# A four-layer graph network on one core: the first layer's edge softmax rewritten as forward and reversed scans, with reordered block copies and head-by-head attention columns

## The chip, the cores and the metric

The kernel runs on one core of a Trainium2 chip. The metric is the device time of one execution in microseconds (us). The engines are named as the profile names them: PE (TensorE; PEld is its weight load), DVE (VectorE), ACT (ScalarE), POOL (GpSimd) and SP (SyncE, which here only issues transfers). DMA is the core's 16 transfer engines. A name such as DVEq or SPq is an engine's queue, in which it issues DMAs or signals.

## What is computed

The graph has 3,125 nodes with 64 features and 100,000 edges. The edges are sorted by target node (`dst`), so the edges of one target are a contiguous segment of the edge list. Four layers follow one another, each on a layer norm with relu of `x`, each added to `x`. Layer 0 is the one whose softmax the change rewrites:

```python
h = jnp.maximum(_layernorm(x, axis=-1), 0.0)
x = x + L0(h, src, dst, edge_type)
...
z = jnp.concatenate([h[src], h[dst], emb_rel[etype]], axis=1)
e = jax.nn.leaky_relu(z @ attn_w1 @ attn_w2, negative_slope=0.01)[:, 0]
m = jax.ops.segment_max(e, dst, num_segments=N)
ex = jnp.exp(e - m[dst])
denom = jax.ops.segment_sum(ex, dst, num_segments=N)
a = ex / denom[dst]
agg = jax.ops.segment_sum(a[:, None] * hs, dst, num_segments=N)
```

Layer 1 sends messages without attention, layer 2 averages over two hops with edge weights, and layer 3 is an attention layer with 8 heads (a softmax per head over the same segments), followed by a feed-forward block and two layer norms.

## The kernel before

Every engine has a program of its own, written out by hand in one block per engine; they meet at semaphores (`S["name"]`). Nothing schedules the work but the order of each program. An edge vector lies in SBUF as 128 rows of 784 columns, so that a scan along a row runs over 784 neighbouring edges, and a carry goes from row to row.

What the program does up to the end of layer 0, in order of time:

- **Inputs and histogram** (0 to 300 us). Edges are loaded, and flags are made that say whether an edge has the same target as the one before it (`notst`, and `negst` for the maximum). PE counts edges per target. From this come each node's first edge (`start_i`), its last edge and its degree.
- **Gathers of the source rows**. POOL issues 784 indirect DMAs of 128 rows each (`tiles`, L617 to L624), eight to a chunk, 98 chunks. SP writes each chunk to DRAM (`stash`, L514 to L519). Chunks 0 to 17 go first, then the 16 dense rows of POOL (L655), then the rest.
- **Look loop** (343 to 663 us). For 196 chunks of 512 edges, DVE makes one-hot rows (L1551, L1552, L1558) and PE multiplies (`look_hit`, `look_sum_up`, L1039 to L1051); the result is the score of each edge without its target's term.
- **Dense blocks** (690 to 1311 us). 25 blocks of 125 targets, each in 7 parts of up to 6 windows of edges. PE multiplies one-hot rows (`part_products`, L1075 to L1086), ACT copies counts from PSUM to SBUF (`counts_part`, L776 to L788), DVE adds weights (`weights_part`, L1596 to L1604) and makes the next part's one-hot rows (`part_hots`, L1584 to L1594). A block ends in two stores by ACT's queue (`store`, L790 to L804). Layers 1 and 2 read these blocks later.
- **Softmax of layer 0** (`softmax(0, 1, 0.01)`, L1756 to L1818). DVE scans forward for the maximum; SP writes the scan to DRAM; POOL gathers each node's last value with 25 indirect DMAs (`from_segments`, L633 to L637); DVE makes a pair per node; POOL scatters it to each node's first edge with 25 indirect DMAs (`to_segments`, L641 to L645); SP loads the result, and DVE spreads it over the segment with a scan. The same four steps follow for the sum. SP's side is `softmax_dmas` (L529 to L540). Window tables (`window_tables`, L1696 to L1747) and the targets of the steps (`step_targets`, L1749 to L1754) are made in between; POOL gathers rows of `d_dst` and of the alphas with `block_rows` (L627 to L630). Each scan over a row is two passes with a carry between them: PE transposes the row ends, DVE scans 128 of them, and PE transposes back (`scan_all`, L1655 to L1680; `chain`, L1118 to L1125).
- **Steps** (1579 to 1920 us). In 816 steps DVE makes a row of weighted one-hots (L1824), and PE multiplies it with 128 gathered rows (`l0_steps`, L964 to L985). The rows are reloaded from the stash by ACT's queue, the first 14 slots ahead of time (`reload`, L731 to L737).

Two other places are touched. In layer 3, DVE multiplies one-hots by the alphas of 8 heads (`step_marks`, L1924 to L1935), with the heads as the inner index of a column; PE then takes each head's columns at a step of 8 (post loop, L1271 to L1289).

Of the kernel before, what the change touches and what calls it, by code (L numbers as in the profile page):

```python
# [44 lines left out]
def gnn_four_layers(  # L45
# [66 lines left out]
    with ctx:  # L112
# [22 lines left out]
        d_max0, d_sum0 = dram("d_max0", (EP, 1)), dram("d_sum0", (EP, 1))  # L135
        d_max3, d_sum3 = dram("d_max3", (EP, H)), dram("d_sum3", (EP, H))
        d_fa0, d_fb0 = dram("d_fa0", (EP, 2)), dram("d_fb0", (EP, 1))
# [67 lines left out]
        dst_i, prev_i, src_i = (ints[:, j * C:(j + 1) * C] for j in range(3))  # L205
# [6 lines left out]
        notst = over(P, C)  # L212
        negst = over(P, C)
        cf_sum = sb("cf_sum", [2 * H, P])
        cf_max = sb("cf_max", [2 * H, P])
        chain_in = sb("chain_in", [P, 2 * H])
# [4 lines left out]
        cnt = sb("cnt", [P, 1])  # L221
# [15 lines left out]
        zrow = qa[:, 0:C]  # L237
        srow_i = qa[:, 4 * C:4 * C + KP].bitcast(I32)
# [185 lines left out]

        D_UNITS = -(-3 * DG // PERB)
# [45 lines left out]
        def _(sp):  # L471
# [9 lines left out]
            edge_loads(dst_i, dst1)  # L481
            edge_loads(w_lin, wt1)
            sp.dma_start(prev_i[0:1, 1:C], dst1[0:1, 0:C - 1]).then_inc(S["edges_in"], 16)
            sp.dma_start(prev_i[1:FULL, :], dst1[0, C - 1:FULL * C - 1].rearrange("(p c) -> p c", c=C)).then_inc(S["edges_in"], 16)
            sp.dma_start(prev_i[FULL:P, 0:REST + 1], dst1[0:1, FULL * C - 1:E]).then_inc(S["edges_in"], 16)
# [43 lines left out]
            def softmax_dmas(turn, nh, lin, d_max, d_sum, d_fa, d_fb, d_al):  # L529
                w = nh * C  # L530
                sp.wait_ge(S["scan_ready"], 2 * turn + 1)
                sp.dma_start(d_max.rearrange("(p c) k -> p (c k)", p=P), lin).then_inc(S["scan_out"], 16)
                sp.wait_ge(S["fill_out"], 16 * NB * (2 * turn + 1))
                sp.dma_start(big[:, 0:2 * w], d_fa.rearrange("(p c) k -> p (c k)", p=P)).then_inc(S["fill_in"], 16)
                sp.wait_ge(S["scan_ready"], 2 * turn + 2)
                sp.dma_start(d_sum.rearrange("(p c) k -> p (c k)", p=P), big[:, 0:w]).then_inc(S["scan_out"], 16)
                sp.wait_ge(S["fill_out"], 16 * NB * (2 * turn + 2))
                sp.dma_start(big[:, w:2 * w], d_fb.rearrange("(p c) k -> p (c k)", p=P)).then_inc(S["fill_in"], 16)
                sp.wait_ge(S["alpha_ready"], turn + 1)
                sp.dma_start(d_al.rearrange("(p c) k -> p (c k)", p=P), qa[:, 0:w]).then_inc(S["alpha_out"], 16)  # L540

            softmax_dmas(0, 1, big[:, 0:C], d_max0, d_sum0, d_fa0, d_fb0, d_al0)
# [32 lines left out]
        def _(pool):  # L575

            nc.gpsimd.memset(dst_i[:, :], E)
            nc.gpsimd.memset(prev_i[:, :], E)
# [72 lines left out]
            tiles(0, d_h0, 0, 18)  # L651
            pool.wait_ge(S["k5_ready"], 1)
# [31 lines left out]
            pool.wait_ge(S["nmx_ready"], 2)  # L684
            pool.wait_ge(S["scan_out"], 16 * 3)
            from_segments(d_max3, nmx, H)
            tiles(1, d_h3, 42, 43)
            pool.wait_ge(S["fill_ready"], 3)
            to_segments(d_fa3, 2 * H)
            tiles(1, d_h3, 43, 52)  # L690
            pool.wait_ge(S["scan_out"], 16 * 4)
            from_segments(d_sum3, nden, H)
            tiles(1, d_h3, 52, 53)
            pool.wait_ge(S["fill_ready"], 4)
# [12 lines left out]
        def _(act):  # L707
# [33 lines left out]

            act.wait_ge(S["codes_out"], 16 * 4)
# [16 lines left out]
            act.wait_ge(S["fills_zero"], 16 * (2 + 1 + 2 * H + H))  # L759
# [11 lines left out]
            act.wait_ge(S["idx_ready"], 1)  # L771
# [177 lines left out]
        def _(pe):  # L949
# [1050 lines left out]
```

## Time and profile before

| what | us |
|---|---|
| median of 3 runs (4228.86 to 4248.32) | 4232.51 |
| the profiled execution's own time | 4223.88 |
| its span | 4222.2 |
| POOL's last gather of layer 0 issued at | 1352.91 |
| alphas written (SP's DMA issued) at | 1559.25 |
| first step of layer 0 at | 1579.19 |

The profiled execution is one of its own, 8.6 us below the median of the runs. Its span starts with the first instruction, and all positions in this text count from there. PE is busy for 68% of the span, DVE for 58%, POOL for 49%, ACT for 15%. In the view by slices, the TensorE clock is granted at about half of full speed (0.5) over most of the span. A row of the timeline gives start, duration, engine, line, operation, and in brackets the idle time of the engine just before, with what ended it.

### The profile page before, as it was taken

The numbers are of one execution on the slowest core, as the hardware profiler recorded it, in microseconds if no ns is written. First come the engines' busy times: TensorE is split into PE (matmuls) and PEld (weight loads), VectorE is DVE, ScalarE is ACT, GpSimd is POOL, SyncE is SP. The second block draws the span as 40 slices with busy tenths as digits, with TensorE's granted clock in tenths as the row PEclk, the third lists the DMA queues.
The fourth block names the chain that finished last, engine by engine and source line by source line (L and its number), as shares of the span: only waits on it lengthen the run. The fifth ranks groups of instructions, "written<-read, shape, count | busy, mean of one in ns | idle before, by whom it ended". The sixth has DMA issues, their size and how long they took to land.

```text
span 4222.2 us, 46013 instructions
## 1 busy us (share of the span) xinstructions
PE 2882.8 (68%) x14094; PEld 2259.2 (54%) x14095; DVE 2443.9 (58%) x4262; ACT 627.8 (15%) x759; POOL 2050.8 (49%) x1842
## 2 busy tenths in 40 slices
PE   2976997777773009997989975777400318998994
PEld 2971124677662009997973335666400008998943
DVE  5778998788776108883010018999908454554513
ACT  0000003555552000001430001222100011000011
POOL 2766777777776660000000008777178787776000
PEclk9555555555555555556989988999855555555565
DMA  3224553767766122221548741111021143343000
GB/s 116 97 64 106 143 135 97 171 172 179 170 165 169 17 63 71 81 60 46 184 152 304 259 160 41 53 50 51 24 59 65 47 154 98 101 118 100 1 1 8
DMA packets 247224, 437.87 MB, mean 104 GB/s; under 512 B 140317, under 2 KB 142216, under 8 KB 233527
## 3 DMA queue, kind: packets, MB, share of 16 engines
q10 hardware_dynamic: 126289, 182.23, 15.5%
q1 hardware_dynamic: 61350, 193.14, 12.6%
q0 software_dynamic: 59456, 60.88, 7.7%
q8 instruction: 69, 1.13, 0.1%
q14 instruction: 60, 0.49, 0.0%
HBM read 277.64 MB, written 158.23 MB: 103 GB/s over the span
## 4 chain that ended last, share of the span: by engine, by line
PE 35%; POOL 26%; issue 13%; DVE 12%; DMA 10%; ACT 1%; DVEq 0%; POOLq 0%; SPq 0%; ACTq 0%
POOL ring L624 21%; PE PS L984 8%; PE PS L1186 6%; DMA ring<-d_h,idx_lin 5%; PE PS L1021 4%; PE PS L1157 3%; DMA d_stash<-ring 3%; PE PS L1221 2%; DVE big L1898 2%; PE PS L1288 2%; PE PS L1268 2%; PE PS L1165 2%; PE PS L1211 2%; DVE big L1678 2%; DVE big L1892 1%
## 5 line engine op out<-in xcount | busy, mean ns | idle before, releaser
L624 POOL DMA_INDIRECT ring<-d_h,idx_lin x1568 | 1737.8, 1108 | 1571.3 <-DMA d_h<-Hn 1025.6
L1083 PE MATMUL PS<-qa 128*125 128x150 bf16 x1050 | 416.1, 396 | 157.6 <-DVE big L1601 66.6
L1268 PEld LDWEIGHTS PS<-arena,s_ring 128*128 128x128 f32 x1968 | 440.1, 331 | 8.2
L1268 PE MATMUL PS<-arena,s_ring 128*128 x1968 | 432.1, 414 | 0.0
L1085 PE MATMUL PS<-qa 128*125 128x150 bf16 x1050 | 401.0, 382 | 0.0
L1083 PEld LDWEIGHTS PS<-qa 128*125 128x125 bf16 x1050 | 262.8, 250 | 191.5 <-issue 185.2
L984 PE MATMUL PS<-arena,s_ring 128*125 x1632 | 336.9, 410 | 1.9 <-DVE s_ring L1824 1.9
L984 PEld LDWEIGHTS PS<-arena,s_ring 128*125 128x125 f32 x1632 | 336.2, 326 | 2.9 <-issue 2.9
L1122 PE MATMUL PS<-ident,ends 128*1 128x128 f32 (+3 forms) x8 | 3.0, 375 | 480.7 <-DVEq L1321 480.7
L1824 DVE TENSOR_SCALAR s_ring<-iota_row,arena 128x125 f32<-128x125 f32 x816 | 277.8, 345 | 76.4 <-ACT arena L728 20.1
L1186 PE MATMUL PS<-big,arena 125*64 125x500 f32 (+1 forms) x700 | 267.9, 545 | 25.7 <-DVEq L1321 25.7
L1085 PEld LDWEIGHTS PS<-qa 128*125 128x125 bf16 x1050 | 264.8, 252 | 0.0
L1122 PEld LDWEIGHTS PS<-ident,ends 128*1 128x1 f32 (+3 forms) x8 | 0.7, 82 | 484.0 <-DVEq L1321 399.1
L1221 PE MATMUL PS<-big,arena 125*128 125x200 bf16 x2352 | 235.9, 250 | 0.4 <-ACT arena L885 0.4
L1211 PE MATMUL PS<-big 128*125 128x128 bf16 x784 | 132.9, 293 | 148.6 <-DVE big L1892 125.6
L1948 DVE TENSOR_TENSOR big<-big,PS 128x512 f32 x123 | 84.6, 688 | 229.3 <-PE PS L1268 229.3
L1221 PEld LDWEIGHTS PS<-big,arena 125*128 125x128 bf16 x2352 | 211.8, 103 | 0.9 <-issue 0.6
L1211 PEld LDWEIGHTS PS<-big 128*125 128x125 bf16 x784 | 106.2, 209 | 194.1 <-DVE big L1892 170.7
L1904 DVE TENSOR_REDUCE qa<-big 128x800 f32 x196 | 193.2, 986 | 28.3
L1186 PEld LDWEIGHTS PS<-big,arena 125*64 125x64 f32 x700 | 93.6, 138 | 199.9 <-issue 173.8
L1898 DVE TENSOR_TENSOR big<-PS,big 128x800 f32<-128x800 f32 x196 | 192.5, 982 | 2.9 <-PE PS L1221 2.7
L784 ACT ACTIVATE big<-PS 125x900 f32<-125x900 f32 (+1 forms) x91 | 165.3, 1846 | 166.7 <-PE PS L1085 131.3
(422 smaller groups left out, 4572.4 us busy)
## 6 DMA issues: line engine op xcount, KB each, us to landing
big<-d_wgt SPq DMA_DIRECT2D x50, 1562.5 KB, 7.0
d_stash<-ring SPq DMA_DIRECT2D x196, 256.0 KB
arena<-d_stash ACTq DMA_DIRECT2D x196, 256.0 KB, 2.8
big<-d_cnt SPq DMA_DIRECT2D x25, 1562.5 KB, 6.5
ring<-d_h,idx_lin POOLq DMA_INDIRECT x1568
d_cnt<-big ACTq DMA_DIRECT2D x13, 1562.5 KB
d_wgt<-big ACTq DMA_DIRECT2D x13, 1562.5 KB
d_cnt<-arena ACTq DMA_DIRECT2D x12, 1562.5 KB
```

The costliest lines, as they stand in the source:

```text
L624: pool.indirect_dma_start(ring[:, HALF * h + s, :], None, table, bass.IndirectOffsetOnAxis(ap=idx_lin[:, CH * i + s:CH * i + s + 1], axis= ...
L984: nc.tensor.matmul(PS[0:NP, bass.ds(to[s], D)], s_ring[:, (j * CH + s) % RING, 0:NP], arena[:, bass.ds(at[s], D)], start=False, stop=False ...
L1021: mm = nc.tensor.matmul(bank(7, NP, 4 * NB), free(s_bf[:, 0:1], [[HALF, NP]], h * W * HALF + s_), free(h_bf[:, 0:1], [[HW * HALF, 4], [HAL ...
L1083: nc.tensor.matmul(bank(3 * half + s // 2, NP, 2 * CW, at), lhs, hot_step(half, s, W, 2 * CW), start=(s % 2 == 0), stop=False, skip_group_ ...
L1085: mm = nc.tensor.matmul(bank(3 * half + s // 2, NP, 2 * CW, at + CW), lhs, hot_step(half, s, W + 2 * CW, 2 * CW), start=False, stop=False, ...
L1186: mm = nc.tensor.matmul(bank(g, D, n), T1[:, hi, :], blk_in[:, slot_no, GW * g:GW * g + n], start=(hi == 0), stop=(hi == NB - 1))
L1211: mm = nc.tensor.matmul(bank(4 + j, NP, P, s * P), free(look_hot[:, 0:1], [[CB, NP]], j * CB * W + s), ident_bf, start=True, stop=True)
L1221: mm = nc.tensor.matmul(bank(2 * j, P, HN, s * (BANK // 2)), look_t[0:NP, j, s * P:(s + 1) * P], src_parts[:, r * HN:(r + 1) * HN], start= ...
L1268: mm = nc.tensor.matmul(PS[:, bass.ds(place[s] + j % SUMS * BANK, D)], marks[:, j % 2, s, :], arena[:, bass.ds(at[s], D)], start=False, st ...
L1824: v_.tensor_scalar(s_ring[:, k % RING, 0:NP], iota_row[:, 0:NP], dstl[:, k:k + 1], alpha0[:, k:k + 1], ALU.is_equal, ALU.mult).then_inc(S[ ...
L1898: v_.tensor_tensor(picked.rearrange("p (s h k) -> p s h k", s=CB, h=H), free(PS[:, 0:1], [[BANK // 2, CB], [NB, H], [1, NB]], 2 * j * BANK ...
L1904: v_.tensor_reduce(qa[:, bass.ds(CB * H * g, CB * H)], picked.rearrange("p (s k) -> p s k", k=NB), AX_X, ALU.add).then_inc(S["look_sum"], 1)
```

## The change

**Softmax of layer 0.** The target's term is now scattered by POOL to each node's first edge early, straight from `nfl` (25 indirect DMAs behind chunk 17), and loaded by SP ahead of the stash of chunk 18 into `fa0`. `softmax0` then works on DVE alone, with PE for the carries and ACT for the exponential: a forward fill of the term, a forward maximum, a reversed maximum (which gives every edge its segment's maximum), subtract, exponential, a forward sum, a reversed fill with the segment's total, a reciprocal over all edges and a multiply. The four passages through DRAM with their 100 indirect DMAs are gone, with `d_max0`, `d_sum0` and `d_fb0`. The reversed scans need a flag row that is one column longer (`notst`, `negst` padded to 792 columns) and carries in the other direction (`cb_sum`, `cb_max`).

**Order of the work.** `window_tables` moves into the look loop, ahead of chunk 25, with its matmul and transpose on PE at the same place. The writing and reading of `d_start` on ACT's queue moves ahead of the code loads. POOL's `block_rows` of `d_dst` moves between chunks 39 and 40. ACT's reload of the first 14 slots moves from ahead of the exponential to behind the targets' rows. DVE no longer waits for the last stores of the blocks ahead of the softmax.

**Block copies.** `counts_part` and `weights_part` now go through a part with the 18 targets of a stretch innermost: they write runs of 18 neighbouring f32 in SBUF and read PSUM at a step of 25 f32 (100 bytes). Before, they read PSUM in order and wrote SBUF at a step of 125 f32 (500 bytes). ACT's copy of a part becomes two copies of 450 elements instead of one of 900.

**Layer 3.** The marks of a step have the head as the outer index and the 16 targets as the inner one; the post loop reads runs of 16 columns instead of a step of 8.

**Inputs.** The targets are loaded one column wider, so that the flags of the next edge come from the same tile; 13 loads instead of 15.

```diff
-            for d in (d_fa0, d_fb0, d_fa3, d_fb3):
+            for d in (d_fa0, d_fa3, d_fb3):
...
+                    if turn == 0 and i == 18:
+                        sp.wait_ge(S["fill_out"], 16 * NB)
+                        sp.wait_ge(S["codes_out"], 16 * 4)
+                        sp.dma_start(fa0, d_fa0.rearrange("(p c) k -> p (c k)", p=P)).then_inc(S["fill_in"], 16)
...
-            softmax_dmas(0, 1, big[:, 0:C], d_max0, d_sum0, d_fa0, d_fb0, d_al0)
+            sp.wait_ge(S["alpha_ready"], 1)
+            sp.dma_start(d_al0.rearrange("(p c) k -> p (c k)", p=P), qa[:, 0:C]).then_inc(S["alpha_out"], 16)
...
             tiles(0, d_h0, 0, 18)
+            pool.wait_ge(S["idx_ready"], 1)
+            pool.wait_ge(S["fills_zero"], 16 * (1 + 2 * H + H))
+            for b in range(NB):
+                pool.indirect_dma_start(d_fa0, bass.IndirectOffsetOnAxis(ap=start_i[:, b:b + 1], axis=0), nfl[:, 1, b:b + 1], None,
+                                        bounds_check=EP - 1, oob_is_err=False).then_inc(S["fill_out"], 16)
...
-            tiles(0, d_h0, 18, NCH)
-
-            pool.wait_ge(S["idx_ready"], 1)
-            pool.wait_ge(S["fills_zero"], 16 * (2 + 1 + 2 * H + H))
-            pool.wait_ge(S["nmx_ready"], 1)
-            pool.wait_ge(S["scan_out"], 16)
-            from_segments(d_max0, nmx, 1)
-            pool.wait_ge(S["fill_ready"], 1)
-            to_segments(d_fa0, 2)
+            tiles(0, d_h0, 18, 40)
             pool.wait_ge(S["k16_ready"], 1)
             pool.wait_ge(S["dst_out"], 16)
+            pool.wait_ge(S["codes_out"], 16 * 4)
             block_rows(d_dst, dstl, "drow0_in")
-            pool.wait_ge(S["scan_out"], 32)
-            from_segments(d_sum0, nden, 1)
-            pool.wait_ge(S["fill_ready"], 2)
-            to_segments(d_fb0, 1)
+            tiles(0, d_h0, 40, NCH)
...
-                last = nc.scalar.activation(free(blk[:, 0:1], [[N, 2], [1, n * WN], [NP, NB]], p * QB * WN),
-                                            free(PS[0:NP, 0:1], [[CW, 2], [BANK // 2, n], [1, CW]], half * 3 * BANK), ACT.Copy)
+                for q in range(2):
+                    last = nc.scalar.activation(free(blk[:, 0:1], [[NP, NB], [WN, n], [1, WN]], q * N + p * QB * WN),
+                                                free(PS[0:NP, 0:1], [[1, NB], [BANK // 2, n], [NB, WN]], half * 3 * BANK + q * CW), ACT.Copy)
...
-            for c in range(L0_SLOTS):
-                reload(0, c, L0_SLOTS, "agg_mm", 0)
-            act.wait_ge(S["exp_in"], 1)
-            nc.scalar.activation(qa[:, 0:C], qa[:, 0:C], ACT.Exp).then_inc(S["exp_done"], 1)
             act.wait_ge(S["k16_sb"], 1)
...
+            act.wait_ge(S["exp_in"], 1)
+            nc.scalar.activation(qa[:, 0:C], qa[:, 0:C], ACT.Exp).then_inc(S["exp_done"], 1)
             step_rows(dstl, 0)
+            for c in range(L0_SLOTS):
+                reload(0, c, L0_SLOTS, "agg_mm", 0)
...
             for j in range(LCHUNKS + 1):
+                if j == TABLES_AT + 1:
+                    window_tables()
...
-            v.wait_ge(S["blk_out0"], 32 * (NB // 2 + 2))
-            v.wait_ge(S["blk_out1"], 32 * (NB // 2 + 1))
...
+            def scan_one(buf, out_buf, flags, cf, ops, neutral, back=0):
+
+                def turned(t, n, first=0):
+                    return bass.AP(t.tensor, t.offset + first + n - 1, [list(t.ap[0]), [-1, n]]) if back else t[:, first:first + n]
...
+            def softmax0():
...
+                scan_one(fa0, b0, notst, cf_sum, SUMOP, 0.0)
+                go(v_.tensor_tensor(q, q, b0, ALU.add))
+                go(v_.scalar_tensor_tensor(q, q, 0.01, q, ALU.mult, ALU.max))
+                scan_one(q, b1, negst, cf_max, MAXOP, -BIG)
+                scan_one(b1, b2, negst, cb_max, MAXOP, -BIG, 1)
+                go(v_.tensor_tensor(q, q, b2, ALU.subtract))
+                mark("exp_in")
+                step_targets()
+                v.wait_ge(S["exp_done"], 1)
+                scan_one(q, b1, notst, cf_sum, SUMOP, 0.0)
+                scan_one(b1, b2, notst, cb_sum, FILLOP, 0.0, 1)
+                go(v_.reciprocal(b0, b2))
+                go(v_.tensor_tensor(q, q, b0, ALU.mult))
+                mark("alpha_ready")
...
-                    n = min(N, PG * TW16 * g) - PG * TW16 * (g - 1)
+                    n = (min(NW16, PG * g) - PG * (g - 1)) * TW16
...
-                                              free(arena[0:D, 0:1], [[H, n]], AT0 + (g - 1) % 2 * PG * P + h),
+                                              free(arena[0:D, 0:1], [[P, n // TW16], [1, TW16]], AT0 + (g - 1) % 2 * PG * P + h * TW16),
```

The order of POOL's program before, from the first tiles of layer 0 to the rows of the alphas (`ring` are the gathered source rows, `d_dense` the dense rows, `nmx` and `nden` a node's maximum and sum, `d_fa` and `d_fb` the segments' first edges):

```order
L624 DMA ring<-d_h,idx_lin 128x64 x144
L655 DMA big<-d_dense,tk_i 128x384 x16
L624 DMA ring<-d_h,idx_lin 128x64 x640
L637 DMA nmx<-d_max,last_i 125x1 x25
L645 DMA d_fa<-nfill,start_i 100352x2 x25
L630 DMA arena<-d_dst,tk_i 128x128 x7
L637 DMA nden<-d_sum,last_i 125x1 x25
L645 DMA d_fb<-nfill,start_i 100352x1 x25
L630 DMA arena<-d_al,tk_i 128x128 x7
```

The same stretch of the changed program:

```order
L620 DMA ring<-d_h,idx_lin 128x64 x144
L651 DMA d_fa<-nfl,start_i 100352x1 x25
L656 DMA big<-d_dense,tk_i 128x384 x16
L620 DMA ring<-d_h,idx_lin 128x64 x176
L626 DMA arena<-d_dst,tk_i 128x128 x7
L620 DMA ring<-d_h,idx_lin 128x64 x464
L626 DMA arena<-d_al,tk_i 128x128 x7
```

The four groups of 25 indirect DMAs between the last tiles and the alphas are gone. One group of 25 stands behind chunk 17 (144 tiles), and the seven rows of `d_dst` stand among the tiles.

The changed program of DVE in the look loop, at chunk 25 (the rows with `s_ring` are the loop's one-hots, those with `big` are the first of `window_tables`, which is 112 rows long):

```order
L1604 TENSOR_SCALAR s_ring<-qa,tk 125x512
L1605 TENSOR_SCALAR s_ring<-qa,tk 100x512
L1611 SCALAR_TENSOR_TENSOR s_ring<-qa,mix_id,PS 81x512
L1546 COPY big<-PS 128x196
L1547 MEMSET big 128x1
L1553 TENSOR_SCALAR big<-big 128x196
L1554 TENSOR_TENSOR big<-big 128x196
L1555 CAST big<-big 128x196
L1556 CAST big<-big 128x196
```

The tables stand inside the loop, and its next one-hots come behind them.

DVE's program before, from the end of the blocks (the scan for the maximum, then the tables, whose first two rows stand at the end):

```order
L1763 MEMSET nmx 125x200
L1764 MEMSET nden 125x200
L1665 SCALAR_TENSOR_TENSOR big<-arena,qa 128x784
L1668 COPY ends<-big 128x1
L1672 MEMSET carry_row 1x1
L1673 SCALAR_TENSOR_TENSOR carry_row<-cf_max,PS 1x128
L1676 COPY carry<-PS 128x1
L1678 SCALAR_TENSOR_TENSOR big<-arena,carry,qa 128x784
L1700 COPY big<-PS 128x196
L1701 MEMSET big 128x1
```

And the changed one at the same place (`b0` to `b2` are parts of `big`; the scan of the target's term, the add and the leaky relu):

```order
L1739 SCALAR_TENSOR_TENSOR big<-arena,qa 128x784
L1740 COPY ends<-big 128x1
L1745 MEMSET carry_row 1x1
L1746 SCALAR_TENSOR_TENSOR carry_row<-cf_sum,PS 1x128
L1749 COPY carry<-PS 128x1
L1750 SCALAR_TENSOR_TENSOR big<-arena,carry,qa 128x784
L1760 TENSOR_TENSOR qa<-qa,big 128x784
L1761 SCALAR_TENSOR_TENSOR qa<-qa 128x784
```

The tables and the two memsets are gone from here, and a scan pair of the target's term stands ahead of the maximum.

## Rows read from the trace of the kernel before

**Rows 1.** Windows of the span by stage: busy time (instructions) of PE, PEld, DVE, ACT, POOL; clock; DMA.

```profile
370.00:660.00 290.00, 260.77 (x535) 56.98 (x534) 264.64 (x535) 0.00 (x0) 229.32 (x186) 0.50 0.53 137
...
765.00:1311.00 546.00, 408.87 (x1886) 378.18 (x1885) 429.17 (x776) 283.61 (x176) 397.04 (x355) 0.50 0.72 172
...
1311.00:1357.00 46.00, 0.83 (x3) 0.25 (x2) 24.26 (x80) 1.28 (x1) 31.19 (x32) 0.50 0.76 195
...
1357.00:1560.00 203.00, 4.05 (x14) 2.23 (x14) 35.75 (x97) 1.94 (x3) 130.69 (x107) 0.50 0.10 15
...
1591.00:1920.00 329.00, 328.66 (x1566) 328.47 (x1565) 266.32 (x771) 1.28 (x1) 0.00 (x0) 0.50 0.23 68
```

**Rows 2.** Timeline of POOL: start, duration, instruction, idle time before it and its releaser.

```profile
341.01 0.94 POOL L655 DMA_INDIRECT big<-d_dense,tk_i  x1 [41.05 <-DVEq L1321]
...
1352.91 0.94 POOL L624 DMA_INDIRECT ring<-d_h,idx_lin  x1 [0.30 <-issue]
...
1561.84 1.00 POOL L630 DMA_INDIRECT arena<-d_al,tk_i  x1 [13.74 <-DMA d_al<-qa]
```

**Rows 3.** Timeline of SP's queue at the start and the end of the softmax.

```profile
1357.31 0.43 SPq L532 DMA_DIRECT2D d_max<-big  x1
...
1559.25 0.32 SPq L540 DMA_DIRECT2D d_al<-qa  x1
```

**Rows 4.** Timeline of DVE from the last block to the first step.

```profile
1329.15 0.23 DVE L1763 MEMSET nmx<- 125x200 f32 x1 [17.94 <-DMA d_wgt<-big]
...
1329.89 1.79 DVE L1665 TENSOR_TENSOR_SCAN big<-arena,qa 128x784 f32<-128x784 f32 x1 [0.18 <-DVE nden L1764]
...
1335.57 0.36 DVE L1700 COPY big<-PS 128x196 f32<-128x196 f32 x1
...
1370.38 0.28 DVE L1746 CAST eq<-PS 30x128 int32<-30x128 f32 x1 [0.57 <-PE PS L1131]
...
1455.81 0.98 DVE L1791 TENSOR_TENSOR qa<-qa,big 128x784 f32<-128x784 f32 x1
...
1466.11 2.22 DVE L1753 TENSOR_SCALAR arena<-arena,k 128x128 f32<-128x128 f32 x7
...
1579.19 20.82 DVE L1824 TENSOR_SCALAR s_ring<-iota_row,arena 128x125 f32<-128x125 f32 x70 [20.05 <-ACT arena L728]
```

**Rows 5.** Timeline of DVE: the first instruction of two parts, two parts apart.

```profile
1290.18 0.38 DVE L1589 TENSOR_TENSOR qa<-qa,big 128x450 bf16<-128x450 bf16 x1
...
1296.01 0.45 DVE L1589 TENSOR_TENSOR qa<-qa,big 128x450 bf16<-128x450 bf16 x1
```

**Rows 6.** Groups of instructions by line and shape: count, busy us, mean ns, idle before.

```profile
L784 ACT ACTIVATE big<-PS 125x900 f32<-125x900 f32 x78 | 144.4, 1886 | 148.0 <-PE PS L1085 112.6 <-DMA d_wgt<-big 35.4
...
L1601 DVE TENSOR_TENSOR big<-big,PS 125x450 f32<-125x450 f32 x78 | 78.1, 1001 | 6.9 <-ACT big L784 6.9
...
L844 ACT ACTIVATE big<-PS 125x500 f32<-125x500 f32 x150 | 83.2, 590 | 119.4 <-PE PS L1165 119.4
...
L1948 DVE TENSOR_TENSOR big<-big,PS 128x512 f32 x123 | 84.6, 688 | 229.3 <-PE PS L1268 229.3
...
L1347 DVE RECIPROCAL st<-st 125x25 f32<-125x25 f32 x7 | 2.2, 313 | 2.6 <-ACT st L711 2.6
...
L1288 PE MATMUL PS<-arena,watt 64*64 64x256 f32 x192 | 90.9, 639 | 0.0
...
L1288 PE MATMUL PS<-arena,watt 64*64 64x53 f32 x16 | 1.9, 292 | 0.0
```

**Rows 7.** Timeline of DVE behind the histogram: two small reads of PSUM.

```profile
288.17 0.19 DVE L1475 COPY deg<-PS 125x25 f32<-125x25 f32 x1 [0.17 <-DVE arena L1467]
...
288.39 0.24 DVE L1476 TENSOR_REDUCE norm<-PS 125x25 f32<-125x75 f32 x1
```

**Rows 8.** Timeline of ACT's queue ahead of the dense blocks.

```profile
679.99 0.27 ACTq L772 DMA_DIRECT2D d_start<-nfl  x1
...
689.62 0.88 ACTq L774 DMA_DIRECT2D eq<-d_start  x1
```

More of the change, by code:

```diff
@@ L204, in gnn_four_layers @@
         ints = big[:, 0:3 * C].bitcast(I32)
-        dst_i, prev_i, src_i = (ints[:, j * C:(j + 1) * C] for j in range(3))
+        dst_i, prev_i, src_i = ints[:, 0:C + 1], ints[:, C + 1:C + 2], ints[:, 2 * C:3 * C]
         ety_i = big[:, 3 * C:4 * C].bitcast(I32)
@@ L237, in gnn_four_layers @@
         zrow = qa[:, 0:C]
+        fa0 = qa[:, 9 * C - 16:10 * C - 16]
+        assert 10 * C - 16 <= K16 * H and C + 3 * DP <= 9 * C - 16
         srow_i = qa[:, 4 * C:4 * C + KP].bitcast(I32)
@@ L1058, in _ @@
                     look_sum_up(j - 1)
+                if j == TABLES_AT:
+                    pe.wait_ge(S["r16_in"], 16)
+                    nc.tensor.matmul(bank(7, P, NW16), ones[0:1, :], r16_f, start=True, stop=True).then_inc(S["r16_tr"], 1)
+                    pe.wait_ge(S["k16_ready"], 1)
+                    nc.tensor.transpose(bank(4, TABS, P), tab_f[:], ident[:]).then_inc(S["k16_tr"], 1)
             look_sum_up(LCHUNKS - 1)
@@ L1116, in _, with chain @@
             chains = [0]
-            def chain(w):
+            def chain(w, back=0):
                 n = chains[0]
@@ L1123, in chain @@
                 pe.wait_ge(S["carry_in"], n + 1)
-                nc.tensor.transpose(bank(6, P, w), carry_row[0:w, 0:P], ident[0:w, 0:w]).then_inc(S["carry_tr"], 1)
+                nc.tensor.transpose(bank(6, P, w), carry_row[0:w, back:back + P], ident[0:w, 0:w]).then_inc(S["carry_tr"], 1)
                 chains[0] += 1
-            pe.wait_ge(S["r16_in"], 16)
-            nc.tensor.matmul(bank(0, P, NW16), ones[0:1, :], r16_f, start=True, stop=True).then_inc(S["r16_tr"], 1)
             chain(1)
-            pe.wait_ge(S["k16_ready"], 1)
-            nc.tensor.transpose(bank(0, TABS, P), tab_f[:], ident[:]).then_inc(S["k16_tr"], 1)
-            for w in (2, 1):
-                chain(w)
+            chain(1)
+            chain(1, 1)
             pe.wait_ge(S["drow0_ready"], 1)
@@ L1136, in _ @@
             chain(1)
+            chain(1, 1)
             pe.wait_ge(S["rows_in"], 16 * KG)
@@ L1677, in scan_all @@
                 for j in range(w):
[L1678 removed]
+                    go(v_.tensor_tensor_scan(col(out_buf, j, w), flags[:, 0:C], col(buf, j, w), carry[:, j:j + 1], op0[0], op0[1]), False)
                 chains[0] += 1
[L1681 removed]
+            MAXOP, SUMOP, FILLOP = (ALU.add, ALU.max), (ALU.mult, ALU.add), (ALU.mult, ALU.max)
@@ new lines, in softmax0 @@
+            def softmax0():
+                q = qa[:, 0:C]
+                b0, b1, b2 = (big[:, 2 * N + j * C:2 * N + (j + 1) * C] for j in range(3))
+                v.wait_ge(S["score_in"], 16)
+                v.wait_ge(S["fill_in"], 16)
+                scan_one(fa0, b0, notst, cf_sum, SUMOP, 0.0)
[12 more added lines that the diff above has]
+                mark("alpha_ready")
@@ L1754, in step_targets, with softmax3 @@
                 mark("drow0_ready")
-            def softmax(turn, nh, slope):
+            def softmax3(nh, slope):
                 w = nh * C
@@ L1818, in softmax @@
                 mark("alpha_ready")
-            softmax(0, 1, 0.01)
+            softmax0()
             v.wait_ge(S["rows_sb"], R_SB)
@@ L1917, in _ @@
             v.wait_ge(S["look_sum"], LOOK_GROUPS + 1)
-            softmax(1, H, 0.2)
+            softmax3(H, 0.2)
             v.wait_ge(S["rows_sb"], R_SB + AL_UNITS)
```

276 lines of the change are left out of this document (134 added, 142 removed).

## The prediction

> **What bounds the kernel now.** I read the view of windows by stage first, then the timelines of POOL and SP around the softmax of layer 0, then DVE's. The windows [rows 1] show where an engine is full and where none is. In the look loop (370 to 660 us) PE and DVE are both busy for 90% of the time; in the dense blocks (765 to 1311) no engine is, but ACT, DVE and PE hand parts to each other; in the steps (1591 to 1920) PE is busy 328.66 of 329 us. The stretch from 1357 to 1560 is different: in 203 us PE works 4.05, DVE 35.75 and ACT 1.94 us, DMA is busy for a tenth, and only POOL works, 130.69 us on 107 indirect DMAs. That is 1.22 us each, and with the 0.30 us between two that POOL's own row shows [rows 2] some 1.5 us. The rest of the stretch is one engine handing to the next through DRAM.
>
> So the softmax is a chain of round trips behind POOL's last gather (1352.91, [rows 2]): SP issues the store of the maxima at 1357.31 and that of the alphas at 1559.25 [rows 3], 201.9 us later. From there to the first step at 1579.19 [rows 4] is 19.9 us, which the change leaves alone (store, POOL's seven row gathers from 1561.84 [rows 2], transposes). The gathers themselves are ready only at 1357, so a softmax without POOL can end no earlier than they do unless POOL gets faster.
>
> **The change, part by part.** After it, the alphas are stored at the later of two times: (a) when SP has issued the last stash, (b) when DVE has the alphas.
>
> (a) POOL's path. Before: 1357.3. Seven gathers of `d_dst` are added among the tiles, at the pitch of 290 us / 186 = 1.56 us of that stretch [rows 1]: +10.9. The 25 scatters are put where POOL waits 41.05 us for the dense rows' table [rows 2]; at 1.5 us they take 38, so 0. SP loads their result ahead of the stash of chunk 18; POOL reaches that chunk's tiles only behind the dense rows, past 341 + 16 x 1.25 = 361, so that load holds up nothing. While DVE makes the tables, POOL can run at its undisturbed pitch of 0.94 + 0.30 = 1.24 [rows 2] instead of 1.56, for 35 us: between 0 and 35 x (1 - 1.24/1.56) = 7 us won; I take 4. POOL's wait for the tables costs nothing: they are made at look chunk 25 of 196, long before its gather chunk 40. Result: **1357.3 + 10.9 - 4 = 1364**.
>
> (b) DVE's path.
> - Before, the last block is ready at 1329.15 - 17.94 = 1311.2; the 17.94 us are the wait for its store [rows 4], which the change drops for DVE.
> - The tables take 1335.57 to 1370.66 = 35.1 us [rows 4]. Before, they lie beside POOL's gathers at no cost. Now they stand in the look loop, where DVE is full: **+35.1**, and 1.5 for filling PE and DVE again. Their input must be there: the writing and reading of `d_start` took 9.6 us between issues on ACT's queue [rows 8], and is moved ahead of the code loads. It needs the histogram's end (288.6 [rows 7] and a few small instructions); POOL's table, behind which the loop starts, is ready at 341 [rows 2]. Some 50 us of room hide it.
> - The block copies. Two parts take 1296.01 - 1290.18 = 5.83 us [rows 5], of which one ACT copy is 1.89 and one DVE add 1.00 [rows 6], and 2.94 are products and hand-offs. With SBUF in order, rows of other lines price them: 590 ns for 500 elements on ACT, so 0.53 for 450 and 1.06 for the two; 688 ns for 512 on DVE, so 0.60 for 450 [rows 6]. Two parts then take 4.60, 0.615 less per part, over 175 parts 108 us. But the stretch moves 546 us x 172 GB/s = 93.9 MB, and at the 195 GB/s of the stretch behind it [rows 1] that needs 482 us, 64 less. ACT already waits 35.4 us for stores of earlier blocks in one of the two buffers [rows 6]. Bounds: 0 (if the strided read of PSUM costs what the strided write of SBUF did) to -108. I take **-57**, near the transfers' bound.
> - The softmax itself. A scan pair with its carry takes 1335.57 - 1329.89 = 5.68 us [rows 4]; five make 28.4. Four elementwise passes at 0.98 [rows 4] make 3.9. A reciprocal over 784 columns: 313 ns for 25 columns against 190 ns for a copy of 25 [rows 6, 7] gives 784 x 4.9 ns = 3.9 above a start of 0.2, at most 784 x 313/25 = 9.8; I take 5. The exponential hides behind the step targets (2.22, [rows 4]). ACT may come to it a few us late, as it writes the tables behind the last store first (17.94 plus two transfers, against 20 us on DVE until the exponential is wanted): 2. Sum **41.5**. A reversed scan has no row before; at twice a forward pass its four passes would cost 4 x 1.8 = 7 more.
>
> (b) ends at 1311.2 + 36.6 - 57 + 41.5 = **1332**, and (a) at 1364 ends last, by 32 us. The alphas are stored 1559.25 - 1364 = **195 us** earlier.
>
> At nothing, with the cover: the reload of 14 x 256 KB = 3.7 MB, now behind the exponential, takes 19 us at 195 GB/s [rows 1] and has the 32 us of slack plus 19.9 to the first step; without the slack some of it would show. Layer 3's marks are made on DVE, which waits 229.3 us for PE there [rows 6]. The post loop's products: 256 columns take 639 ns and 53 take 292 [rows 6], 1.71 ns per column, so the fuller last group costs 16 x 11 x 1.71 ns = 0.3 us; that strided columns cost anything now isn't seen in these two rows, so I take no gain, with 10 of those 90.9 us as the bound. The inputs: two loads fewer, four small flag operations more at DVE's 0.2 us for narrow ones and 0.98 for wide ones: +1.5 (0 to 3).
>
> Sum against the profiled execution: 4223.9 - 195 + 1.5 = 4030. The median of the runs lies 8.6 above that execution, so **4039** for the median. A measurement of this kernel can tell about 0.5%, 21 us, from no change.
>
> **A rule against the copies.** The row that bears on strided PSUM is small: 75 elements read at a step of 100 bytes take 0.24 us, where 25 in order take 0.19 [rows 7]; 50 elements for 0.05 us is no penalty, though both are mostly start. The Trainium skill, page "Advanced Engine Details and Errata", section "Memory Cachelines", says that SBUF wants at least two hits on a line of 16 bytes, and that in PSUM, with lines of 8 bytes, every two consecutive elements should be contiguous for best throughput. Its first half agrees with the 1886 ns against 590 above; by its second half the new read loses what the new write wins, and the sum would be 4065, the first rival.
>
> **The rivals.**
>
> *1. The blocks don't get faster.* Strided reads of PSUM cost what strided writes of SBUF did. Then (b) ends at 1311.2 + 36.6 + 41.5 = 1389 and sets the end: 170 us won, own time 4055, median **4064**; with the parts 0.2 us slower each, 35 more, 4099. For it: every element of the new read lies 100 bytes from the last, and the two copies each have a start. Against it: the 0.24 us row.
>
> *2. POOL gets faster too.* POOL's mean gather is 397.04 / 355 = 1.12 us in the blocks and 31.19 / 32 = 0.97 once they have ended [rows 1]. If the long strided passes of DVE are what slows it, 355 x 0.15 = 53 us go, (a) falls to 1311, and (b) at 1332 to 1337 ends last: 224 us won, median about **4011**. Against it: the one-hots and adds remain, and the pitch behind the blocks, 46 / 32 = 1.44, is little under the 546 / 355 = 1.54 in them.
>
> *3. Slower than before.* A strided element of PSUM costs twice what a strided one of SBUF does: the copies of a part take 3.8 us on ACT and 2.0 on DVE, two parts take 8.7, 1.43 more per part, +251 us. The blocks end at 1311.2 + 36.6 + 251 = 1599, the alphas come at 1640, 81 later than now: own time 4306, median **4315**. It turns from gain to loss when the blocks end later than 1559 - 41.5 = 1517.5, +170 us, which is ACT's and DVE's copies of a part at 4.8 us together instead of 2.9. No row shows a factor like that; only that none shows a long strided read of PSUM at all leaves it open.
>
> That the change doesn't do what it says is hardly possible here: the 100 indirect DMAs are gone from POOL's order.
>
> **How the numbers follow.** Forecast 0.57, rival 1 0.23, rival 2 0.15, rival 3 0.05. The predicted time is the forecast's. The range takes in rival 2 with its bound (4009), and rival 1 with some of its slower parts (4088); above it lie its rest and rival 3. Faster by over 0.5% are the first three: 0.93 (the worst of rival 1 shades into rival 3, 0.02 for no change); slower 0.05.
>
> **What would show it.** Alphas stored near 1364, and the last stash issued just ahead of that; one copy of ACT at 0.5 to 0.6 us and DVE's add at about 0.6; the blocks ending near 1291 and `alpha_ready` work on DVE done by 1335; a hole of 35 us in the look loop's one-hots; the first step 20 us behind the alphas' store; 329 us of steps. The prediction is wrong if DVE's last multiply of the softmax, not the last stash, releases the store of the alphas, if ACT's copies stay at 0.9 us or more, if the first step waits for the reload instead of the alphas, or if a later layer changes by over 10 us.

## The result, and the profile after

The changed kernel takes 3956.06 us (median of 8 runs, 3947.22 to 3961.96) against 4231.75 for the kernel before beside it: a ratio of 0.9344, 95% interval 0.9329 to 0.9359. That is 276 us less, where the prediction said 194, and below the low end of its range, 4009. The profiled execution's span is 3952.3 us, 269.9 less than before.

The spans add up in four pieces. The store of the alphas comes at 1339.22 instead of 1559.25 [rows 3]: 220.0 us won, and the first step of layer 0 at 1359.16 instead of 1579.19 [rows 4], the same 220.0. The post loop of layer 3 begins at 3795.49 instead of 3999.79, so 15.7 us are given back in between. From the post loop's begin to the next stage it takes 70.9 us instead of 135.5: 64.6 won. The end brings another 1.0.

Timelines of the changed kernel (DVE, POOL, SP and PE; start, duration, engine, line):

```profile
392.25 0.36 DVE L1546 COPY big<-PS 128x196 f32<-128x196 f32 x1 [1.89 <-PE PS L1053]
...
427.50 0.48 DVE L1604 TENSOR_SCALAR s_ring<-qa,tk 125x512 bf16<-125x512 uint8 x1 [0.25 <-DVE eq L1592]
...
1298.55 0.94 POOL L620 DMA_INDIRECT ring<-d_h,idx_lin  x1 [0.30 <-issue]
...
1341.80 0.94 POOL L626 DMA_INDIRECT arena<-d_al,tk_i  x1 [42.31 <-DMA d_al<-qa]
...
1299.33 1.79 DVE L1739 TENSOR_TENSOR_SCAN big<-arena,qa 128x784 f32<-128x784 f32 x1 [0.38 <-DVE big L1682]
...
1333.05 5.05 DVE L1770 RECIPROCAL big<-big 128x784 f32<-128x784 f32 x1
...
1338.14 0.97 DVE L1771 TENSOR_TENSOR qa<-qa,big 128x784 f32<-128x784 f32 x1
...
1359.16 2.93 DVE L1847 TENSOR_SCALAR s_ring<-iota_row,arena 128x125 f32<-128x125 f32 x11 [20.05 <-ACT arena L719]
...
1339.22 0.32 SPq L538 DMA_DIRECT2D d_al<-qa  x1
...
3800.85 1.91 PE L1273 MATMUL PS<-ident,big 128*64 128x128 f32 x16 [1.74 <-DVEq L1315]
...
3802.69 3.67 PE L1282 MATMUL PS<-arena,watt 64*64 64x256 f32 x16
```

Here the reader sees the chain of layer 0. The tables stand in the look loop from 392 to 427. POOL issues its last gather at 1298.55 (1352.91 in [rows 2]) and then waits 42.31 us. DVE starts the scans at 1299.33, needs 5.05 us for the reciprocal, and ends with the multiply at 1338.14 + 0.97 = 1339.11; 0.11 us later SP stores the alphas. So DVE's path ends last, not the last stash, which is one of the signs of being wrong that the prediction names.

Windows of the changed kernel (busy time of PE, PEld, DVE, ACT, POOL; clock; DMA share and GB/s), for the blocks, the softmax, the steps of layer 0, the products of layer 1, and the post loop:

```profile
735.00:1299.00 564.00, 463.54 (x2152) 432.75 (x2152) 418.41 (x878) 174.00 (x375) 404.94 (x402) 0.50 0.77 182
...
1299.00:1339.00 40.00, 4.92 (x17) 2.64 (x17) 32.95 (x42) 3.23 (x4) 0.49 (x1) 0.50 0.71 187
...
1361.00:1703.00 342.00, 342.00 (x1631) 342.00 (x1630) 278.64 (x810) 1.28 (x1) 0.00 (x0) 0.50 0.22 66
...
1759.00:1977.00 218.00, 218.00 (x1886) 215.88 (x1886) 0.00 (x0) 93.68 (x198) 0.00 (x0) 0.96 0.45 162
...
3800.00:3862.00 62.00, 61.15 (x359) 41.66 (x360) 15.63 (x23) 16.58 (x35) 0.00 (x0) 1.00 0.00 1
```

Against [rows 1], the softmax's stretch has shrunk from 203 us with POOL at work to 40 us in which DVE is busy for 33. The steps of layer 0 are still PE's. The post loop has its TensorE clock at the upper level (1.00, 2.4 GHz) throughout. The kernel before, over its stretch of layer 1's products and over the post loop:

```profile
1975.00:2186.00 211.00, 211.00 (x1884) 208.93 (x1883) 0.00 (x0) 93.13 (x198) 0.00 (x0) 1.00 0.46 167
...
4005.00:4125.00 120.00, 119.85 (x354) 59.39 (x355) 15.02 (x22) 15.77 (x33) 0.00 (x0) 0.63 0.00 1
```

The post loop had a mean clock of 0.63 there, and layer 1's products had 1.00 where the changed kernel has 0.96: 211 us against 218.

Groups by line and shape of the changed kernel, which answer to [rows 6]:

```profile
L775 ACT ACTIVATE big<-PS 125x450 f32<-125x450 f32 x156 | 76.9, 559 | 192.8 <-PE PS L1082 134.2 <-DMA d_wgt<-big 58.6
...
L1654 DVE TENSOR_TENSOR big<-big,PS 125x450 f32<-125x450 f32 x78 | 48.0, 615 | 1.3 <-ACT big L775 1.3
...
L1282 PE MATMUL PS<-arena,watt 64*64 64x256 f32 x192 | 44.0, 379 | 0.0
...
L1282 PE MATMUL PS<-arena,watt 64*64 64x64 f32 x16 | 1.1, 218 | 0.0
```

ACT's copy of 450 takes 559 ns, two of them 1.12 us where one of 900 took 1.89. DVE's add takes 615 ns where it took 1001. A read of PSUM at a step of 100 bytes costs neither engine anything that shows: 1.24 ns per element on ACT against 1.18 for the 500 in order [rows 6], 1.37 on DVE against 1.34. The product of 256 columns, which the prediction took as unchanged, takes 379 ns instead of 639; part of that is the clock (1.00 against 0.63), as the first experiment shows.

### The profile page after: what moved, and what is told of

It reads as the page before. It is cut to its first block, busy times and chain, and to the rows that moved or that the text cites. A ratio compares the mean times of both kernels' runs of the same rounds, so it can differ in the third digit from the quotient of the medians.

```text
span 3952.3 us, 46035 instructions
## 1 busy us (share of the span) xinstructions
PE 2832.7 (72%) x14097; PEld 2256.0 (57%) x14098; DVE 2383.0 (60%) x4263; ACT 479.5 (12%) x934; POOL 1905.2 (48%) x1767
## 4 chain that ended last, share of the span: by engine, by line
PE 50%; DVE 18%; POOL 13%; issue 11%; DMA 6%; DVEq 1%; ACT 1%; ACTq 1%; SPq 0%; POOLq 0%
POOL ring L620 10%; PE PS L975 9%; PE PS L1180 7%; PE PS L1080 6%; PE PS L1082 5%; PE PS L1013 4%; PE PS L1151 4%; PE PS L1215 3%; DMA qa<-d_code 3%; DVE big L1921 3%; PE PS L1262 2%; DMA arena<-d_code 2%; PE PS L1159 2%; PE PS L1205 2%; DVE big L1915 1%
## 5 line engine op out<-in xcount | busy, mean ns | idle before, releaser
L620 POOL DMA_INDIRECT ring<-d_h,idx_lin x1568 | 1673.8, 1067 | 1577.1 <-DMA d_h<-Hn 1037.3
L1036 PE MATMUL PS<-s_ring,arena 125*81 125x512 bf16 x196 | 127.4, 650 | 80.3 <-DVE s_ring L1605 78.8
L1013 PE MATMUL PS<-s_ring 128*125 128x100 bf16 x784 | 180.1, 409 | 0.0
```

The lines of the kernel that those rows point to most:

```text
L620: pool.indirect_dma_start(ring[:, HALF * h + s, :], None, table, bass.IndirectOffsetOnAxis(ap=idx_lin[:, CH * i + s:CH * i + s + 1], axis= ...
L1013: mm = nc.tensor.matmul(bank(7, NP, 4 * NB), free(s_bf[:, 0:1], [[HALF, NP]], h * W * HALF + s_), free(h_bf[:, 0:1], [[HW * HALF, 4], [HAL ...
```

## The experiments

Eleven runs. Each names the median, and, but for a single run, the ratio to the kernel before on the same chip with its interval; the changed kernel's own ratio is 0.9344.

**Marks and post loop put back.**

```diff
-                                    free(eq_all[:, 0:1], [[TW16, CH], [0, H], [1, TW16]], j % 2 * CH * TW16),
-                                    free(qa[:, 0:1], [[H, CH], [1, H], [0, TW16]], j * CH * H), ALU.mult))
+                                    free(eq_all[:, 0:1], [[TW16, CH], [1, TW16], [0, H]], j % 2 * CH * TW16),
+                                    free(qa[:, 0:1], [[H, CH], [0, TW16], [1, H]], j * CH * H), ALU.mult))
...
-                                              free(arena[0:D, 0:1], [[P, n // TW16], [1, TW16]], AT0 + (g - 1) % 2 * PG * P + h * TW16),
+                                              free(arena[0:D, 0:1], [[H, n]], AT0 + (g - 1) % 2 * PG * P + h),
```

> The changed kernel with layer 3's marks and the post loop's read put back (head inner, step of 8). Theory 1 (the post loop's read step costs 65 us by itself, as 16 matmuls take 7.6 us against 3.67): about 3956 + 65 = 4021, and L1288's 16 matmuls at 7.55 whatever the granted clock. Rival (the clock granted in the post loop rose for another reason, such as where in the run it falls): within 10 us of 3956, the loop still at the upper clock level.

Measured 4017.59 us, ratio 0.9507 (0.9461 to 0.9552): 61 us above the changed kernel's median, 69 by the two ratios. PE's timeline in its post loop (16 transposes of 128x128 at L1273, 16 matmuls of 256 columns at L1282, which are two rows for each of the 8 heads):

```profile
3791.73 1.91 PE L1273 MATMUL PS<-ident,big 128*64 128x128 f32 x16 [1.74 <-DVEq L1315]
...
3793.57 7.55 PE L1282 MATMUL PS<-arena,watt 64*64 64x256 f32 x16
...
3821.90 3.62 PE L1273 MATMUL PS<-ident,big 128*64 128x128 f32 x16
```

The transposes take 1.91 us at the upper clock level and 3.62 at the lower; the matmuls beside either take 7.55 to 7.60. So at the upper level the read at a step of 32 bytes sets their time. The window over that loop has a mean clock of 0.67:

```profile
3790.00:3910.00 120.00, 118.27 (x357) 57.85 (x358) 16.38 (x24) 17.01 (x35) 0.00 (x0) 0.67 0.00 1
```

It is the same in the kernel before, where these transposes took a time between the two:

```profile
4070.38 2.93 PE L1279 MATMUL PS<-ident,big 128*64 128x128 f32 x16
...
4073.24 7.55 PE L1288 MATMUL PS<-arena,watt 64*64 64x256 f32 x16
...
4073.24:4080.79 7.55, 7.55 (x18) 2.48 (x18) 1.36 (x2) 1.07 (x2) 0.00 (x0) 0.90 0.00 0
...
4008.67:4016.27 7.60, 7.60 (x18) 3.17 (x18) 1.36 (x2) 1.07 (x2) 0.00 (x0) 0.50 0.01 2
```

The last two rows are windows over 16 strided matmuls each: 7.55 us with the clock at 0.90, 7.60 with it at 0.50. At the lower level most of that isn't the step's. The run with DVE's adds put back (below), whose post loop reads in order, begins that loop in a stretch at 0.50, and its first 16 matmuls take 7.09 there:

```profile
3838.74 7.09 PE L1282 MATMUL PS<-arena,watt 64*64 64x256 f32 x16
...
3838.74:3845.83 7.09, 7.09 (x18) 3.54 (x18) 1.36 (x2) 1.07 (x2) 0.00 (x0) 0.50 0.01 2
```

So the order of the columns is worth 0.5 of 7.6 us at the lower level and half of the time at the upper one (3.67). It pays here because the clock is up while the loop runs: in seven traces with reads in order or at 8 bytes (1.00 over these matmuls), and in the eighth, the one just shown, from the second group on. In the five traces with reads at 16 or 32 bytes it goes up and down. Why it does, no run here shows.

**The same part alone in the kernel before.** The edit is the reverse of the one above, on the kernel before.

> The kernel before with only the marks and the post loop's read changed. Theory 1: 4232 - 65 = 4167, 16 matmuls at 3.7 us, transposes at 1.9. Rival: within 10 us of 4232.

Measured 4167.29 us, ratio 0.9868 (0.9818 to 0.9917): 57 us below the kernel before on its chip (4224.67), with 16 matmuls at 3.66. Theory 1 holds both ways: the marks' order brings the time in either kernel. The rival, a clock that rose for another reason, falls as the cause; that the clock's level has a part in the 65 us, the rows at 0.50 show.

**A step of 2 columns, and of 4.** The marks are written in pairs, or in fours, of heads:

```diff
+                for k in range(2):
+                    go(v_.tensor_tensor(marks[:, j % 2].rearrange("p s (g d k) -> p s g d k", k=2, d=TW16)[:, :, :, :, k],
+                                        free(eq_all[:, 0:1], [[TW16, CH], [0, H // 2], [1, TW16]], j % 2 * CH * TW16),
+                                        free(qa[:, 0:1], [[H, CH], [2, H // 2], [0, TW16]], j * CH * H + k), ALU.mult))
...
+                                              free(arena[0:D, 0:1], [[P, n // TW16], [2, TW16]], AT0 + (g - 1) % 2 * PG * P + h // 2 * 2 * TW16 + h % 2),
```

> The changed kernel with the marks in pairs of heads, so that the post loop reads at a step of 2 columns (8 bytes); DVE makes the marks in two instructions instead of one, beside 230 us of idle time. If any step costs what a step of 8 did: 16 matmuls at 7.55 us, about 4021. If a step of 8 bytes is free: 3.67 us, about 3956. In between: the cost grows with the step.

Measured 3962.46 us, ratio 0.935 (0.9325 to 0.9375), the changed kernel's time. PE's timeline:

```profile
3803.93 1.91 PE L1273 MATMUL PS<-ident,big 128*64 128x128 f32 x16 [1.74 <-DVEq L1315]
...
3805.77 3.69 PE L1282 MATMUL PS<-arena,watt 64*64 64x256 f32 x16
```

> The changed kernel with the marks in groups of 4 heads, so that the post loop reads at a step of 4 columns (16 bytes); four instructions of DVE for the marks instead of one. If the cost sets in between a step of 2 (3.69 us for 16 matmuls) and 8 (7.55): 3.7 us if 16 bytes still are free, 7.5 if the cost is whole from there on, in between if it grows with the step. About 3960 or 4021, or between.

Measured 4074.91 us in one run; PE's timeline, and DVE's group of the marks over the stage's steps:

```profile
3864.10 1.91 PE L1273 MATMUL PS<-ident,big 128*64 128x128 f32 x16 [1.74 <-DVEq L1315]
...
3865.94 7.44 PE L1282 MATMUL PS<-arena,watt 64*64 64x256 f32 x16
```

```profile
L1955 DVE TENSOR_TENSOR s_ring<-eq,qa 128x256 f32<-128x256 f32 x486 | 298.2, 614 | 16.8
```

A step of 8 bytes is free (3.69 us), one of 16 costs all that one of 32 did (7.44). The run's time is longer than expected for another reason: four instructions for the marks take 298.2 us instead of 148.2, and the steps of layer 3 grow from 490 to 557 us. The cover that the prediction named for the marks, DVE's wait for PE, took in only part of it: it shrank from 230.0 to 134.2 us, and PE stood idle ahead of the steps for some 70 us instead of 18. The Trainium skill, page "Advanced Engine Details and Errata", section "Memory Cachelines", says that SBUF wants at least two hits on a line of 16 bytes; the runs agree beside transposes at the upper clock level, with 3.69 us where two f32 of a line are read and 7.44 where one is.

**Both block copies put back, and alone in the kernel before.** The edits are the change's diff of `counts_part` and of `part_psum`, `part_sb`, `rest_psum`, `rest_sb`, reversed:

```diff
-            return free(PS[0:NP, 0:1], [[1, NB], [BANK // 2, n], [NB, WN]], half * 3 * BANK + first * (BANK // 2) + at)
+            return free(PS[0:NP, 0:1], [[BANK // 2, n], [NB, WN], [1, NB]], half * 3 * BANK + first * (BANK // 2) + at)
...
-            return free(blk[:, 0:1], [[NP, NB], [WN, n], [1, WN]], part * QB * WN)
+            return free(blk[:, 0:1], [[WN, n], [1, WN], [NP, NB]], part * QB * WN)
```

> The changed kernel with both block copies put back (SBUF at a step of 500 bytes). Theory 2 (the copies' order sets the pace of the blocks and of POOL): blocks 55 us longer, POOL's mean gather in them back from 1.01 to 1.12 us and its last gather near 1350, DVE's alphas still last: about 3956 + 55 = 4011. Rival (POOL got faster because the 100 indirect DMAs and their waits are gone, not through the copies): POOL's mean stays at 1.01 and its last gather near 1299, with the same 4011.

Measured 4008.86 us, ratio 0.9474 (0.9426 to 0.9521). POOL's last gather comes at 1346.4, the alphas' store at 1396.0.

> The kernel before with only the block copies changed. Theory 2: POOL's mean gather falls to 1.01, its last gather comes 50 to 60 us earlier (near 1297), the round trips follow unchanged: about 4232 - 55 = 4177. Rival (POOL isn't slowed by the copies): last gather near 1353, within 10 us of 4232, since the blocks' end is hidden behind the gathers.

Measured 4185.71 us, ratio 0.9891 (0.9838 to 0.9944): 39 us less, where 55 were expected. POOL's last gather comes at 1302.0, 51 us earlier, and the alphas at 1508.5, also 51 earlier. The profiled span is only 36 shorter, so 15 are given back behind the softmax, 4.0 of them in the steps of layer 0 and 6.6 in layer 1's products.

What POOL does in the middle of the blocks is one row of the windows for each kernel (its busy time and instructions are the fifth pair). The changed kernel:

```profile
900.00:1250.00 350.00, 289.50 (x1345) 270.20 (x1345) 262.01 (x549) 108.76 (x235) 251.65 (x249) 0.50 0.80 191
```

Changed, both copies put back, and then the kernel before with the new copies:

```profile
900.00:1250.00 350.00, 263.53 (x1216) 243.75 (x1216) 278.02 (x501) 182.44 (x113) 259.51 (x232) 0.50 0.73 173
```

```profile
900.00:1250.00 350.00, 287.69 (x1336) 268.68 (x1337) 262.10 (x550) 108.03 (x233) 252.72 (x248) 0.50 0.77 189
```

251.65 / 249 = 1.01 us per gather with the new copies and 252.72 / 248 = 1.02 in the kernel before with them, against 259.51 / 232 = 1.12 with the old ones and 1.12 in the kernel before [rows 1]. Theory 2 holds, and its rival falls: what makes POOL's gathers dearer is the copies, not the round trips. The place of the last gather scatters more than this mean does: with the marks alone changed in the kernel before, it comes at 1331.48 and not at 1352.91, though POOL's program is the same. With the new copies it lies between 1297.8 and 1302 in six traces, and at 1323.27 where the tables are moved (below).

**Each copy put back alone.** First DVE's adds (the edit above alone), then ACT's copies (the edit of `counts_part` alone).

> The changed kernel with DVE's adds alone put back to a step of 500 bytes in SBUF. Theory 3 (it is DVE's strided passes that slow POOL): POOL's mean gather in the blocks back to about 1.12 us, the blocks some 20 us longer, about 3976. Rival (ACT's copies slow POOL): POOL's mean stays at 1.01, the blocks still some 20 us longer.

```profile
900.00:1250.00 350.00, 269.77 (x1247) 250.00 (x1247) 281.73 (x517) 101.57 (x218) 251.74 (x234) 0.50 0.73 176
```

> The changed kernel with ACT's copies alone put back (one copy of 900 at a step of 500 bytes). Theory 3: POOL's mean gather stays at 1.01 us, the blocks 35 to 40 us longer, about 3993. Rival: POOL's mean back to 1.12.

```profile
900.00:1250.00 350.00, 277.83 (x1290) 258.64 (x1290) 259.38 (x529) 193.40 (x120) 249.77 (x241) 0.50 0.76 182
```

Measured 3989.75 (0.9407, 0.9386 to 0.9428) and 3977.11 (0.9379, 0.9357 to 0.9401). My sizes were the wrong way round: the last products of the blocks come 35 us later with DVE's adds put back, 22 with ACT's copies. Put back, ACT's copy costs more time than DVE's add (0.77 us a part against 0.39), but the add makes PE wait longer: ahead of a part's products PE is idle for 57 us between 900 and 1250 in the changed kernel, 77 with the adds put back and 69 with the copies, most of it until an add of DVE's. POOL's mean is 251.74 / 234 = 1.08 and 249.77 / 241 = 1.04: both slow it, DVE's adds over twice as much. Theory 3 (DVE alone) and its rival (ACT alone) are each half right.

**The softmax and its moves alone**, with all three edits above together.

> The changed kernel with the marks, the post loop and the block copies all put back: what stays is the softmax by scans, the moved tables and rows, and the loads. If the three parts add up (theory): 4232 - 156 = 4070 to 4076, with the blocks' end and then DVE's alphas last. Rival (the parts cover for each other, for instance POOL's last gather near 1346 hides the slower blocks): 4011 to 4040.

Measured 4073.26 us, ratio 0.9612 (0.9591 to 0.9634): 163 us below the kernel before. The parts add up: 163 for the softmax, some 53 for the copies, some 60 for the marks, against 276 in all.

**The tables moved behind the look loop.** In the changed kernel DVE's path ends last, and DVE waits 9.3 us for PE behind the look loop.

```diff
-                if j == TABLES_AT + 1:
-                    window_tables()
...
             mark("k5_ready")
+            window_tables()
             v.wait_ge(S["kpos_tr"], 1)
...
-            tiles(0, d_h0, 18, 40)
+            tiles(0, d_h0, 18, 56)
```

> The changed kernel with the window tables moved from look chunk 25 to the place behind the look loop where DVE waits 9.3 us for PE and ACT to turn the dense rows; POOL's rows of the targets go from gather chunk 40 to 56. Theory (DVE's path to the alphas is the one that ends last, with POOL's gathers done 42 us before): the look loop ends 42 us earlier (no tables, no refilling), the tables cost 35 less the 9.3 of idle time, the alphas come 14 to 18 us earlier: about 3940. Rival (another wait takes its place, as PE or POOL waits for the later tables): 3956 or more.

> The changed kernel itself, unaltered, as the partner of the run with the moved tables on the same chip: 3956 by every theory.

Measured 3963.84 us (0.9381, 0.9357 to 0.9404) against 3949.91 (0.9332, 0.9315 to 0.9349) for the changed kernel on the same chip: the forecast falls. Its premise doesn't: DVE's multiply still ends the path, with POOL's last gather at 1323.27. But the alphas come at 1336.68, 2.5 us earlier than in the changed kernel's first trace and 0.5 earlier than in its trace here. The tables cost what was expected there, but the look loop ends only some 27 us earlier instead of 42. Longer waits for the codes' loads are 5 of the missing 15 (36.5 us in all against 31.1); the rest stays open. And layer 3's look, which the edit doesn't touch, is longer:

```profile
2339.00:2822.00 483.00, 355.91 (x3107) 308.70 (x3106) 429.76 (x580) 116.55 (x195) 308.61 (x325) 0.92 0.16 44
```

against the changed kernel's

```profile
2352.00:2815.00 463.00, 337.36 (x3108) 291.73 (x3107) 428.99 (x581) 116.58 (x195) 311.13 (x325) 0.98 0.16 46
```

The granted clock is 0.92 there instead of 0.98, and the stretch 483 us instead of 463. In the trace of the changed kernel on the same chip the stretch is 464 us too. Why the clock is granted less in this run, I can't say. No version here beats the changed kernel.

## Why the prediction was wrong, point by point

- **What bounded the kernel** was read rightly: a chain of round trips behind POOL's last gather. It is gone, and the 19.9 us from the alphas' store to the first step stayed (19.94).
- **(b), DVE's path**, was forecast to end at 1332 and ended at 1339. The blocks got 54 us faster (57 forecast), the softmax took 39.8 us (41.5), the reciprocal 5.05 (5, a choice between 4.1 and 9.8). The look loop ended 42 us later instead of 36.6. A reversed scan takes 1.79 us, as a forward one does. That 57 came so near is in part luck. The working let two parts take 4.60 us and cut its 108 us down to the transfers; in the trace two parts inside a block take 5.18:

```profile
1193.72 0.39 DVE L1642 TENSOR_TENSOR qa<-qa,big 128x450 bf16<-128x450 bf16 x1 [0.94 <-PE PS L1082]
...
1198.90 0.39 DVE L1642 TENSOR_TENSOR qa<-qa,big 128x450 bf16<-128x450 bf16 x1 [0.54 <-PE PS L1082]
```

  DVE waits there for PE, whose 12 products of a part follow one another 0.2 us apart. Stores hold a block only at its start, where ACT waits for one (58.6 us in the row of the copies above) and PE behind it, 3.8 us a block.
- **(a), POOL's path, is the first step that failed**: "1357.3 + 10.9 - 4 = 1364". POOL's last stash comes at 1304. I let the blocks get faster and left POOL's gathers in them at their old price. With the old copies put back the last gather comes at 1346, 48 us later than with the new ones: these 48 of the 60 are what the step left out, give or take the scatter of 20 us. The tables' pause let POOL issue 62 indirect DMAs from 370 to 450 instead of 54, some 12 us at 1.56 each, where I had taken 4: 8 more. The last 4 have no row.
- Rival 2 was this mechanism, and its time for the alphas was 224 us won, measured 220. I gave it 0.15, on the ground that the one-hots and adds remain. They do, but the price hangs on the strided passes.
- **The marks and the post loop are the second step that failed, and the larger miss**: "I take no gain, with 10 of those 90.9 us as the bound". It is 65 us in the profiled run and 57 to 69 in the runs; with the marks alone put back the changed kernel takes 4017.59, inside the range of 4009 to 4088. I compared 256 columns with 53, both at a step of 8 columns, so the slope of 1.71 ns held the stride's price in both. In order, with the clock at 1.00, the slope is (379 - 218) / (256 - 64) = 0.84. The trace of before could have shown it: its strided matmuls take 7.55 us at a clock of 0.90 and 7.60 at 0.50, so faster clocking left them as they were. The 64.6 us are 47.7 of matmuls (92.8 busy before, 45.1 after) and 17 of transposes and the rest, which now run at the upper clock level. In these 47.7 the order and the clock are not to be had apart: at 0.50 the read in order would win 0.5 us of 7.6.
- **The miss adds up**: against the profiled execution 4030 was forecast and 3954.03 measured, 76 us. The alphas make 25 of it, the post loop 65, the end and the inputs' 1.5 together 2.5, less the 15.7 given back.
- The 15.7 us given back lie in stages that the prediction held at nothing: 4.0 in the steps of layer 0 (342.4 against 338.4), 6.5 in layer 1's products, the rest in smaller pieces. They don't go with an edit: the changed kernel with the marks alone put back has layer 1's products at 211.6, and the changed kernel itself has them at 226 (clock 0.93) in its second trace. That they are differences of the granted clock is what layer 1's rows show; why, stays open.
- **The rule against the copies**: by what the Trainium skill, page "Advanced Engine Details and Errata", section "Memory Cachelines", says of PSUM, I had worked out that the blocks would get no faster. The 559 and 615 ns speak against that for ACT and DVE here. Its other half, on SBUF's lines, was the one that counted, for the copies and for PE's read in the post loop, to which I did not apply it.

## What to carry to other kernels

Price an access at a step against the same operation in order, never against a shorter one at the same step; for PE's reads of f32 in SBUF, 8 bytes of step were free here and 16 doubled a matmul's time at the upper clock level. Look at rows of either level before you call a matmul's time the clock's or the read's. When an engine is made cheaper, price the neighbours again that work beside it: here the sum was the later of two paths, and the edit that shortened one shortened the other too. An edit that looks like a formality (a layout of marks) deserves the same working as the main one.

## What the runs showed of the hardware

- 16 matmuls of 256 columns, f32, whose moving operand (the one that streams through) is read at a step of 32 bytes take 7.60 us at a clock of 0.50 and 7.55 at 0.90. Read in order they take 7.09 at 0.50 and 3.67 at 1.00. At 8 bytes they take 3.69, and at 16 bytes 7.44, each beside transposes at the upper level.
- In the post loop the clock stays at the upper level when the reads are in order, and falls and rises between the levels when they are at 16 bytes or more (1.00 against 0.63 and 0.67), with PE busy all along in both. Why, stays open.
- POOL's issue of an indirect DMA is dearer while other engines write SBUF at a step of 500 bytes: 1.01 us with neither pass at that step, 1.04 with ACT's copies, 1.08 with DVE's adds, 1.12 with both.
